# Order of the small work in the opening of a sixteen-head attention

**Trace summary.** One profiled execution on the slowest core, in us unless ns is written; L12 is line 12 of the kernel. 1 busy time (PEld: TensorE's weight loads), 2 busy tenths in 40 slices (PEclk: granted clock), 3 DMA queues, 4 the chain that ended last, 5 costly groups with the idle time before them and its releaser, 6 DMA issues.

```text
span 824.4 us, 20874 instructions
## 1 busy us (share of the span) xinstructions
PE 717.0 (87%) x7976; PEld 492.4 (60%) x7976; DVE 562.0 (68%) x1423; ACT 409.7 (50%) x748; POOL 413.4 (50%) x907
## 2 busy tenths in 40 slices
PE   5699899998999999999699666866999999688884
PEld 2366677775666666666488423533666666476763
DVE  3777777865677766765368677664888887457673
ACT  3367677764222222222366346835777776445551
POOL 7677565763103101011464386687555646558863
PEclk9699999999999999999999768995999999989998
DMA  4745333204443234441011035222423320001111
GB/s 136 190 146 184 119 92 99 60 3 103 106 102 86 61 65 105 103 102 29 26 40 52 0 96 179 84 73 81 118 80 102 95 67 3 14 14 52 36 31 39
DMA packets 68546, 65.37 MB, mean 79 GB/s; under 512 B 4752, under 2 KB 58720, under 8 KB 68192
## 3 DMA queue, kind: packets, MB, share of 16 engines
q1 hardware_dynamic: 67728, 60.09, 27.6%
q10 hardware_dynamic: 720, 3.95, 1.4%
HBM read 39.64 MB, written 5.51 MB: 55 GB/s over the span
## 4 chain that ended last, share of the span: by engine, by line
PE 24%; POOL 10%; DVE 10%; ACT 4%; issue 2%; DMA 1%; DVEq 0%; POOLq 0%; ACTq 0%
PE later_ps L500 3%; PE later_ps L486 2%; POOL n_rough L90 2%; DVE n_stats L72 2%; PE later_ps L472 2%; PE later_ps L490 1%; ACT a_probs L408 1%; PE later_ps L524 1%; DVE a_rowmax L364 1%; POOL a_xn L207 1%; PE later_ps L570 1%; POOL x L1781 1%; ACT a_parts_t L1271 1%; PE later_ps L2007 1%; PE later_ps L1935 1%
## 5 line engine op out<-in xcount | busy, mean ns | idle before, releaser
L88 POOL TENSOR_SCALAR n_eps_var<-n_mv 128x4 f32<-128x4 f32 (+1 forms) x31 | 11.5, 370 | 197.9 <-DVE n_mv L79 183.5
L734 ACT ACTIVATE m_silu<-ps_s 128x512 f32<-128x512 f32 x64 | 38.2, 597 | 117.5 <-PE ps_e L772 116.0
L364 DVE TENSOR_REDUCE a_rowmax<-later_ps 128x8 f32<-128x1024 f32 x64 | 78.2, 1222 | 23.1 <-PE later_ps L472 22.0
L364 DVE TENSOR_REDUCE a_rowmax<-ps_s 128x8 f32<-128x1024 f32 x64 | 78.1, 1220 | 20.7 <-PE ps_s L472 19.7
L408 ACT ACTIVATE a_probs<-later_ps 128x1024 f32<-128x1024 f32 x64 | 65.6, 1025 | 29.7 <-PE later_ps L490 27.9
L695 DVE TENSOR_TENSOR m_prod<-m_silu,ps_e 128x512 f32<-128x512 f32 x64 | 43.8, 684 | 52.4 <-ACT m_silu L734 52.4
L408 ACT ACTIVATE a_probs<-ps_e 128x1024 f32<-128x1024 f32 x64 | 65.5, 1024 | 26.7 <-PE ps_e L490 23.4
L771 PE MATMUL ps_s<-m_xs,wp 128*128 128x512 f32 x128 | 67.2, 607 | 0.0
L772 PE MATMUL ps_e<-m_xs,wp 128*128 128x512 f32 x128 | 66.3, 600 | 0.0
L337 POOL TENSOR_TENSOR a_negmax<-a_zeros,a_rowmax 128x16 bf16<-128x16 f32 x64 | 14.2, 222 | 82.7 <-DVE a_rowmax L364 82.5
L700 DVE TENSOR_TENSOR m_hid<-m_prod,a_parts_t 128x512 f32<-128x512 f32 x64 | 44.3, 692 | 7.0
(11 more groups left out here) (396 smaller groups left out, 1939.5 us busy)
## 6 DMA issues: line engine op xcount, KB each, us to landing
a_parts_t<-a_q_parts SPq DMA_DIRECT2D x96, 128.0 KB, 2.5
a_parts_t<-combine SPq DMA_DIRECT2D x16, 768.0 KB, 9.8
a_ctx_b<-ctx_t SPq DMA_DIRECT2D x24, 256.0 KB, 3.5
a_parts_t<-a_k_parts SPq DMA_DIRECT2D x48, 128.0 KB, 2.5
a_parts_t<-key_parts SPq DMA_DIRECT2D x48, 128.0 KB, 2.9
a_parts_t<-combine SPq DMA_DIRECT2D x16, 256.0 KB, 3.8
a_cs<-ctx_t SPq DMA_DIRECT2D x16, 256.0 KB, 2.6
key_parts<-a_k_parts SPq DMA_DIRECT2D x8, 384.0 KB, 2.7
```

What stands on the lines that cost most here:

```text
L364: dve.tensor_reduce(self.rowmax[n % self.BUFS][:, :, 4 * half:4 * half + 4], self.ps_s, AX.X, ALU.max).then_inc(self.max_ready, 1)
```

**Timings so far.**

| | before |
|---|---|
| median of the runs | 821.79 us |
| profiled execution's own time, and its span | 826.4 us, 824.4 us |
| TensorE busy | 717.0 us (87%) |
| VectorE, ScalarE, GpSimd busy | 562.0, 409.7, 413.4 us |
| TensorE busy, granted clock, 28 to 32 us | 2.98 of 4.00 us, 0.97 |
| the same, 32 to 36 us | 0.00 of 4.00 us, 0.88 |
| the same, 36 to 40 us | 3.38 of 4.00 us, 0.50 |
| the same, 40 to 44 us | 3.92 of 4.00 us, 0.50 |
| the same, 60 to 80 us | 19.85 of 20.00 us, 1.00 |
| VectorE, GpSimd busy, 60 to 80 us | 16.28, 15.60 of 20.00 us |
| GpSimd's clears of the value tiles and pick, 14.41 to 20.38 us | 1.80+0.34+0.39+1.87+0.31+0.31 and 1.04 us |
| GpSimd's inversion of one group, first start to last end | 28.08 to 30.56 us |
| GpSimd's cut of the second group's keys | 26.16 to 27.99 us |
| TensorE's turn of the second batch's negated maxima | from 42.54 us |

**Reference program.**

```python
def _layernorm(x, axis=-1, eps=1e-05):
    m = jnp.mean(x, axis=axis, keepdims=True)
    v = jnp.var(x, axis=axis, keepdims=True)
    return (x - m) / jnp.sqrt(v + eps)
...
        scores = jnp.einsum('bhqd,bhkd->bhqk', qh, kh) / jnp.sqrt(jnp.asarray(D_K, jnp.float32))
        attn = jax.nn.softmax(scores, axis=-1)
        out = jnp.einsum('bhqk,bhkd->bhqd', attn, vh)
        concat = out.transpose(0, 2, 1, 3).reshape(bs, -1, D_MODEL)
        return concat @ Wo.T + bo
...
        logits = _l2norm(xf) @ _l2norm(gate_w).T
```

**Change tried.** In the opening of the kernel: GpSimd inverts group 0 alone, waits for its normalised rows, cuts the first keys, inverts group 1 and cuts the first queries, and only then clears the value tiles and makes `pick`. VectorE normalises group 0 before it cuts the biases. The copy of the bias rows goes behind step 7, the square and sum of the gate's rows behind step 9, statistics of groups 3 to 7 to steps 8 to 12, and with them the later inversions, the gate's norms and its scaling by one or two steps. TensorE turns the gate's rows after the work of step 18, and the wait for their copy goes from the beginning of step 19 to the values' matmul of that step (`lent`), which is the next writer of the bank.

```diff
@@ -144,6 +144,7 @@
         H, DK, PAIRS = self.H, self.DK, self.PAIRS
         self.g, self.x, self.norm, self.tg, self.ctx_t, self.w = g, x, norm, tg, ctx_t, w
         self.biases, self.after, self.scratch, self.kept_values, self.ahead = biases, after, scratch, values, scratch is not None
+        self.lent = None
         self.parts_t = [sb(f"parts_t{i}", [128, 2, PAIRS, GT], BF16) for i in range(3)]
         self.v_aug = [sb(f"v_aug{i}", [T, GB, H, 32]) for i in range(2)]
         self.xn = [sb(f"xn{i}", [T, GB, D]) for i in range(2)]
@@ -572,6 +573,8 @@
         n = self.group(s, 3, self.V_LAG)
         if n is not None and not self.ahead:
             pe.wait_ge(self.q_rest, min(n + 2, GROUPS))
+            if n == 3 and self.lent is not None:
+                pe.wait_ge(self.lent, 1)
             pe.wait_ge(self.ctx_in[n % 3], 16 * (n // 3 + 1))
             for j in range(GB):
                 last = pe.matmul(self.ps_a[:, j], self.ctx_b[n % 3][:, j], w["wkv_t"][:, D:2 * D], start=True, stop=True)
@@ -1495,22 +1498,24 @@
                 pool.wait_ge(w_loaded[0], 16)
                 pool.tensor_copy(g["ident_bf"][:], w["ident"]).then_inc(ident_made, 1)
                 pool.wait_ge(halves_made, 1)
+                norm_a.invert(pool, 0, 1)
+                pool.wait_ge(a0.xn_ready, 1)
                 a0.gpsimd(pool, 1)
-                norm_a.invert(pool, 0, 2)
+                norm_a.invert(pool, 1, 2)
+                a0.gpsimd(pool, 2)
                 a0.clear_values(pool, 0)
                 a0.clear_values(pool, 1)
                 pool.wait_ge(w_loaded[1], 16)
                 pool.tensor_copy(pick[:], w["pick"].unsqueeze(2).to_broadcast([128, 8, 128])).then_inc(pick_made, 1)
-                a0.gpsimd(pool, 2)
                 a0.gpsimd(pool, 5)
                 norm_a.invert(pool, 2, 3)
                 a0.gpsimd(pool, 7)
                 a0.gpsimd(pool, 6)
                 for s in range(8, a0.STEPS):
                     a0.gpsimd(pool, s)
-                    if s == 9:
+                    if s == 10:
                         norm_a.invert(pool, 3, 5)
-                    if s == 10:
+                    if s == 11:
                         gate_norms()
                     if s == 13:
                         norm_a.invert(pool, 5, 8)
@@ -1550,25 +1555,26 @@
                 a0.vector(dve, 0)
                 loaded_stats(0)
                 loaded_stats(1)
+                a0.normalise(dve, 0)
                 bias_cuts()
-                a0.normalise(dve, 0)
                 a0.vector(dve, 1)
                 a0.normalise(dve, 1)
                 a0.vector(dve, 4)
                 loaded_stats(2)
                 a0.vector(dve, 6, 5)
-                loaded_stats(3)
-                dve.wait_ge(bias_rows, 1)
-                dve.tensor_copy(biases[:], ps_r).then_inc(biases_made, 1)
-                dve.wait_ge(gate_loaded, 32)
-                dve.tensor_tensor(gsq[:], gr[:], gr[:], ALU.mult).then_inc(gate_step, 1)
-                dve.wait_ge(gate_step, 1)
-                dve.tensor_reduce(gn[:, 0:1], gsq[:], AX.X, ALU.add).then_inc(gate_step, 1)
                 for s in range(7, a0.STEPS):
                     a0.vector(dve, s)
-                    if 4 <= s - 3 < GROUPS:
-                        loaded_stats(s - 3)
-                    if s == 12:
+                    if s == 7:
+                        dve.wait_ge(bias_rows, 1)
+                        dve.tensor_copy(biases[:], ps_r).then_inc(biases_made, 1)
+                    if s == 9:
+                        dve.wait_ge(gate_loaded, 32)
+                        dve.tensor_tensor(gsq[:], gr[:], gr[:], ALU.mult).then_inc(gate_step, 1)
+                        dve.wait_ge(gate_step, 1)
+                        dve.tensor_reduce(gn[:, 0:1], gsq[:], AX.X, ALU.add).then_inc(gate_step, 1)
+                    if 3 <= s - 5 < GROUPS:
+                        loaded_stats(s - 5)
+                    if s == 14:
                         dve.wait_ge(gate_step, 8)
                         dve.tensor_scalar(gr[:], gr[:], gn[:, 3:4], None, ALU.mult).then_inc(gate_step, 1)
                     if s == 18:
@@ -1594,6 +1600,7 @@
                 pe.wait_ge(w_loaded[1], 16)
                 pe.matmul(ps_c[:, 0:1], w["wo0"], w["bv0"], start=True, stop=True)
                 pe.matmul(ps_c[:, 1:2], w["wo2"], w["bv2"], start=True, stop=True).then_inc(bias_mapped, 1)
+                a0.lent = gate_made
                 keep_busy(pe, banks["s"][:, 0:GT], w["ident"], wp[:, 0:GT], 4)
                 for s in (1, 4):
                     a0.tensor(pe, s)
@@ -1611,13 +1618,11 @@
                     if s == 14:
                         pe.wait_ge(ones_made, 1)
                         pe.wait_ge(tg_made, 1)
+                    a0.tensor(pe, s)
                     if s == 18:
                         pe.wait_ge(gate_step, 9)
                         pe.wait_ge(a0.q_rest, 5)
                         pe.transpose(ps_gate[:, 0:E], gr[:], w["ident"][0:E, 0:E]).then_inc(gate_turned, 1)
-                    if s == 19:
-                        pe.wait_ge(gate_made, 1)
-                    a0.tensor(pe, s)
                     if s in EXPERT_AT:
                         if EXPERT_AT[s] == 0:
                             for i in range(2, 5):
```

**After the run.** The kernel needs nearly the same time, 0.34% less.

| | before | after |
|---|---|---|
| median of 20 runs each | 823.12 us | 820.78 us |
| lowest and highest of them | 820.23, 826.86 us | 816.94, 822.96 us |
| ratio, with its 95% interval | | 0.9966 (0.9951 to 0.9981) |
| a second comparison (35 and 12 runs) | 822.63 us | 819.34 us |
| its ratio | | 0.9956 (0.9939 to 0.9973) |

The change makes the kernel faster by 2.3 us in the first comparison and 3.3 us in the second. The two profiled spans differ by 5.5 us, and at the end of the first attention the traces are 7.0 us apart: the last batch's normalised output starts at 193.56 us before and at 186.56 us after. So the question is why 7 us in a pair of traces are some 3 us in the runs.

What follows compares the result with a forecast made beforehand. The prediction took TensorE as all but continuously busy after the first 100 us, so a head start there should reach the end. Start gains of 3.9 us plus 2.6 us from the gate made 6.5, from 821.8 to 815.3 us, range 812.3 to 819.3.

Steps and rivals of the forecast that it cites:

- The first normalisation would start 2.1 us earlier: Opening: GpSimd inverts group 0 alone from about 9.95 us, so VectorE normalises near 12.45, not 14.51: 2.1 us won.
- The second batch would stand less: TensorE's 4.78 us stand at 36.41 us: VectorE, with less work, could let it into step 8 near 34.2, not 38.6.
- both start gains: Earlier first normalisation and shorter second-batch stand in the opening: together about 3.9 us, not 6.5.
- The cap: Second batch: GpSimd's queue, with some 6 us of clears and picks, limits both start gains to about 3.9 us.
- GpSimd's cut of the second keys: Opening: about 6 us of clears and picks come before this cut, which ends near 29.9 us, not 28.0.
- the second batch's negated maxima: Second batch: GpSimd's queue gives them near 38.6 us, where TensorE took them at 42.5.
- The gate's transpose and wait would give 2.6 us: Steps 18 and 19: behind the batch work, TensorE's waits of 1.7 and 1.1 us go; about 2.6 us, less the transpose.
- The sum of 3.9 and 2.6 us: Whole kernel: start gains plus gate gain make 6.5 us, from 821.8 to about 815.3 us.
- start term: The opening's part of the sum, first normalisation and second batch together: about 3.9 us.
- a head start reaches the end: After the first 100 us TensorE is all but continuously busy, so a lead won there should reach the kernel's end.

Runs made afterwards that it cites:

- The gate's part alone: Kernel before with only the gate rows' transpose put behind step 18's work and the wait for its copy ahead of step 19's values: ratio 0.9995, 822.58 us.
- the start's part alone: Changed kernel with the gate rows' transpose and wait put back ahead of steps 18 and 19, `lent` left None: ratio 1.0013 against before, 823.58 us.

**Why the prediction was right and wrong.**

The direction was right: the kernel is faster, by 2.3 us (ratio 0.9966, 0.9951 to 0.9981) and 3.3 us (0.9956) in two comparisons. The forecast was 6.5 us, 821.8 to 815.3 us; the measured 820.78 us lies outside the range of 812.3 to 819.3 us. Of the 5.5 us between forecast and measurement, 4.2 are the gain and 1.3 are the starting point, a median of three executions where 20 give 823.12 us.

**The main cause of the small gain: a lead of 7.0 us between two single executions was not the lead between typical ones, and what there is of it was not all kept behind the first attention.** The waits were summed from one execution of before, of 826.4 us, 3.3 us above the median of 20. In the traces the change did bring the first attention's end forward by 7.0 us (193.56 to 186.56). Timed by itself, with everything behind it cut off, the first attention with its store takes 213.64 us before and 209.14 us after (medians of eight executions each): 4.5 us. So some 2.5 us of the 7.0 were not in the typical pair. The whole kernels are 2.3 and 3.3 us apart, so 1.2 to 2.2 us more go behind the attention; this last is a difference of medians from different calls.

Where the 2.5 us come from is argued, not shown. The opening of before was seen in two forms. In four traces TensorE's granted clock is 0.50 from 36 to 44 us and the eleventh batch's maxima start at 78.60 to 78.99 us; in one, of the kernel cut behind the first attention, the clock is back at 1.00 from 40 us on and they start at 76.39 us. The times of the cut kernel would fit a typical execution with the quicker form. It also fits that in six traces of whole kernels the stages behind the attention took 629.7 to 632.6 us: a median execution of before with the slow opening would leave them only 627.5 us (821.1 of span less 193.56). Against it stands that one of the four slow openings is in an execution of 822.83 us, of a kernel whose median is 822.58, with only the gate's transpose and wait moved; and that before took a median of 826.67 us in one call and 822.43 in another while its first attention by itself took the same to 0.2 us. So the opening does not by itself tell long executions from ordinary ones, and no trace of a whole kernel has the quicker one.

**Step by step.**

- *The first normalisation would start 2.1 us earlier.* Right: 1.82 us (14.51 to 12.69). What was not foreseen is that it is also shorter, 1.11 us and not 2.51, with no GpSimd clear beside it, and the chain won 3.2 us there.
- *The second batch would stand less, and GpSimd's queue would cap both start gains together at 3.9 us.* The stand went as forecast: 4.78 us became 1.54. The cap did not act. GpSimd's cut of the second keys ended at 27.79 us and not near 29.9, since most of the clears went into its idle time, and it had the second batch's negated maxima ready at 36.45 us, 1.4 us before TensorE, busy with scores and keys, turned them (forecast near 38.6 us; weights loaded at 37.42, the matmul at 37.85). The lead there was 5.1 us by the weight load (42.54 to 37.42), and 4.4 us at the eleventh batch. That the sum's 3.9 us lies near it is in part luck: with other executions' clocks the same part is worth 0.8 to 4.9 us.
- *The gate's transpose and wait would give 2.6 us.* Right in the trace: from the eleventh batch's maxima to the fifteenth's it was 21.42 us before (78.60 to 100.02) and 18.84 after (74.18 to 93.02), 2.58 us less, and with that part alone the attention ended 2.45 us earlier.
- *The sum of 3.9 and 2.6 us holds for the median of 821.8 us.* This step failed. Its waits are those of an execution of 826.4 us, and one value was taken for a start term that the traces put anywhere from 0.8 to 4.9 us. In that pair of traces the sum was even low (6.5 forecast, 7.0 measured at the attention's end); in the timed first attention it was 4.5 us. Taken from 826.4 us, 6.5 us give 819.9 us, between the 819.3 and 820.8 us of the two comparisons, but the two profiled executions are 5.5 us apart, so this too is in part luck.
- *TensorE is all but continuously busy behind the opening, so a head start reaches the end.* This step failed too. Through the rest of the attention the 7.0 us were kept to 0.01 us, batch by batch. But where the experts begin TensorE stands for short spells, and its clock may fall: in one trace of the change it was 0.50 from 190 to 195 us, in another of the same program 1.00, and they were 2.8 us apart from there to the end of these experts. In the first pair of traces before and after, 5.67 of the 7.0 us came through that place. And later TensorE is not all but continuously busy: in the trace of before it worked 79.9 of the 100 us from 400 to 500 us and 77.8 of the next 100, at granted clocks of 0.86 and 0.85. From the last activation of these experts to the end the six traces need 430.1 to 433.1 us with the same code.

The page on TensorE in the Trainium skill ("TensorE: Matmul & The Clock Gate", Part 1) says that the window over which TensorE's activity is judged is free-running and does not reset when a kernel starts. The traces agree as far as they go: one opening, the clock first falling at 18.0 us in one execution and at 16.1 us in another.

**What stays open.** The gate's part alone (2.45 us earlier in the trace) took the time of before, ratio 0.9995 (0.9977 to 1.0012), and the start's part alone, 3.67 us earlier in the trace, 1.0013 (0.9996 to 1.0029), yet both together give 0.9956 to 0.9966. In its trace the start's part lost 1.3 of its 3.67 us where the experts begin, with about 6.8 us at the low clock there against 3.4 in before; one trace doesn't say how often. Why the change as a whole gains in time what neither part does was not found.

**What to carry to other kernels.**

Compare the profiled execution's own time with the median before any stand is read from it, and the median with more than three executions: here the profile was 3.3 us above the median of 20, more than the 2.3 us that the change brought. Price a stretch that runs at the low clock behind a stand as a range, since the same program can lose it or not. And time a changed stage cut out by itself, in many executions, before its head start in a pair of traces is believed: 7.0 us were 4.5 us here. Move small dependent work of a shared bank behind the step's batch work; where the bank's next writer is far, that wait was gone from every trace of the moved version, though alone it gave no time that could be measured.

**What the runs showed of the hardware.**

The normalisation of a group on VectorE (four operations of 128x128) differs with what GpSimd does at the same time. It took 2.51 us beside GpSimd's clears (one of 128x2048 first), 1.11 us with no GpSimd operation beside it, and for the second group, beside GpSimd's cut of the queries and from 20.13 us a clear,

```profile
18.32 4.08 DVE L208 TENSOR_SCALAR a_xn<-x,na_mv,na_rstd 128x128 f32<-128x128 f32 x4
...
18.34 0.61 POOL L326 CAST a_q_parts<-a_q_left 128x512 bf16<-128x512 f32 x1
```

(timeline of the kernel after) 4.08 us. In the kernel before, beside the same cut but with no clear behind it, the second group's took 2.38 us. "SBUF — State Buffer" of the Trainium skill, section "Who interferes with whom", says that `tensor_scalar` on VectorE can enter a mode that needs the port pair shared with GpSimd, and that the one to issue second blocks until the first has finished. The durations are in line with it; no run here took the modes apart.

TensorE's granted clock, in the same code, was at 0.50 twice for about 10.2 us in one execution (from 18.0 and 35.1 us on), and for 10.3 and 6.8 us in another (from 16.1 and 33.2 us on); with eight matmuls in the stand it stayed at 1.00 from 26 to 50 us.
